# Expert stage of a four-layer block: shared and routed experts in one program block, 16-bit one-hots, an eight-slot ring for the last loads, and five of sixteen tiles weighed by TensorE

### What is the reference?

```python
def _L1_ffn_ref(hidden_states, gate_w, shared_gate_w, w13, w2, se_gate_up_w, se_down_w):
    ...
    gu = x @ se_gate_up_w.T
    shared = silu(gu[:, :I_sh]) * gu[:, I_sh:] @ se_down_w.T          # I_sh = 704
    shared = shared * sigmoid(x @ shared_gate_w.T)
    probs = softmax(x @ gate_w.T)                                     # 60 experts
    weights, sel = top_k(probs, 4)
    cw = zeros((M, 60)).at[arange(M)[:, None], sel].add(weights)
    # for every expert e, summed:
    #   acc + cw_e * ((silu(x @ w13_e.T[:, :176]) * (x @ w13_e.T)[:, 176:]) @ w2_e.T)
    return (shared + sparse)
x = x + _L1_ffn_ref(_layernorm(x), ...)
```

### What does the change do?

The one-hots, the indices and the column numbers that they are compared with are 16-bit, the one-hots in a tile of their own; each index is stored twice in a row, and the compare runs over pairs. The two subtractions ahead of the exponentials move from the end of the first block into the second, to the fifth step of the shared expert, and the exponentials on ScalarE with them, to the sixth. The second and the third block become one block, with one set of PSUM banks, so that no barrier stands between them, and all 16 row loads are issued in one loop; two waits at the end of GpSimd's part go. At the end, the results are loaded into eight slots in the place of the routed weights. Tiles 5, 7, 9, 11 and 13 are weighed by TensorE: four multiplications of the results by diagonal matrices of the token's weights, which VectorE writes while the shared expert runs, are summed in PSUM, and VectorE adds the sum to the residual once. Each of these tiles changes places with its successor in the order of work.

```diff
-    iota = sb("d_iota", [P, MOE])
+    iota = sb("d_iota", [P, MOE], BF16)
...
-    top_f = sb("d_top_f", [P, TILES, 8])
+    top_b = sb("d_top_b", [P, TILES, 8, 2], BF16)
+    hot = sb("d_hot", [P, TILES, MOE_TOP, MOE], BF16)
...
-            greatest = top_l[:, :, 0:1]
-            nc.vector.tensor_tensor(top[:, :, :], top_l[:, :, :], greatest.to_broadcast([P, TILES, 8]), ALU.subtract)
-            nc.vector.tensor_tensor(logits[:, :, 0:MOE], logits[:, :, 0:MOE], greatest.to_broadcast([P, TILES, MOE]),
-                                    ALU.subtract).then_inc(s["lready"], 1)
...
+    ON_PE = (5, 7, 9, 11, 13)
+    weights_of = g["ctxT"][:, :, :].rearrange("p c t -> p (c t)")[:, 0:len(ON_PE) * MOE_TOP * P].rearrange(
+        "p (m k t) -> p m k t", k=MOE_TOP, t=P)
+    HIDDEN_AHEAD = 3
...
-            for n in range(ROWS_AHEAD):
+            for n in range(ROW_SLOTS):
...
-            pool.wait_ge(s["scattered"], 16 * HALF * MOE_TOP)
-            pool.wait_ge(s["scattered_late"], 16 * HALF * MOE_TOP)
-
-        @block.tensor
-        def _(pe):
+
+    def shared_on_tensor(pe):
...
-        @block.scalar
-        def _(act):
-            act.wait_ge(s["lready"], 1)
-            nc.scalar.activation(pr[:, :, 0:MOE], logits[:, :, 0:MOE], ACT.Exp)
-            nc.scalar.activation(pr[:, :, MOE], logits[:, :, MOE], ACT.Exp, scale=-1.0)
-            nc.scalar.activation(top[:, :, :], top[:, :, :], ACT.Exp).then_inc(s["exp_done"], 1)
+    def shared_on_scalar(act):
             for n in range(STEPS):
+                if n == SH_CHUNKS - 1:
+                    act.wait_ge(s["lready"], 1)
+                    nc.scalar.activation(pr[:, :, 0:MOE], logits[:, :, 0:MOE], ACT.Exp)
+                    nc.scalar.activation(pr[:, :, MOE], logits[:, :, MOE], ACT.Exp, scale=-1.0)
+                    nc.scalar.activation(top[:, :, :], top[:, :, :], ACT.Exp).then_inc(s["exp_done"], 1)
                 shared_silu(act, n, psU[:, n % 2])
...
             def one_hot(k):
-                return nc.vector.tensor_tensor(chosen[:, :, k, :], top_f[:, :, k:k + 1].to_broadcast(wide_shape),
-                                               iota[:, :].unsqueeze(1).to_broadcast(wide_shape), ALU.is_equal)
+                def by_twos(table):
+                    return table.rearrange("p i (e z) -> p i e z", z=2)
+
+                return nc.vector.tensor_tensor(by_twos(hot[:, :, k, :]),
+                                               by_twos(iota[:, :].unsqueeze(1).to_broadcast(wide_shape)),
+                                               top_b[:, :, k, :].unsqueeze(2).to_broadcast([P, TILES, MOE // 2, 2]), ALU.is_equal)
+
+            def differences():
+                greatest = top_l[:, :, 0:1]
+                nc.vector.tensor_tensor(top[:, :, :], top_l[:, :, :], greatest.to_broadcast([P, TILES, 8]), ALU.subtract)
+                nc.vector.tensor_tensor(logits[:, :, 0:MOE], logits[:, :, 0:MOE], greatest.to_broadcast([P, TILES, MOE]),
+                                        ALU.subtract).then_inc(s["lready"], 1)
...
-                    link(nc.vector.tensor_tensor(mask[:, :, :], chosen[:, :, 0, :] if k == 1 else mask[:, :, :], chosen[:, :, k, :], ALU.add))
+                    link(nc.vector.tensor_tensor(mask[:, :, :], hot[:, :, 0, :] if k == 1 else mask[:, :, :], hot[:, :, k, :], ALU.add))
...
-                    last = nc.vector.tensor_tensor(chosen[:, :, k, :], chosen[:, :, k, :], slot_of[:, :, :], ALU.mult)
+                    last = nc.vector.tensor_tensor(chosen[:, :, k, :], hot[:, :, k, :], slot_of[:, :, :], ALU.mult)
...
+            def spread_weights(m):
+                for k in range(MOE_TOP):
+                    nc.vector.tensor_scalar(weights_of[:, m, k, :], ident[:, :], top[:, ON_PE[m], k:k + 1], None, ALU.mult)
+
+            pieces = (earlier_tiles, blocks_of_experts, rows_of_tokens, rows_of_choices, differences, probabilities)
+            pieces += tuple((lambda m=m: spread_weights(m)) for m in range(len(ON_PE)))
...
-    sc = ctx.enter_context(ExitStack())
-    psX = sc.enter_context(nc.psum_tensor("d_psX", [P, 2, BLK], F32))
-    psH = sc.enter_context(nc.psum_tensor("d_psH", [P, 2, BLK], F32))
-    psY = sc.enter_context(nc.psum_tensor("d_psY", [P, 2, BLK], F32))
-    psS = sc.enter_context(nc.psum_tensor("d_psS", [P, 1, BLK], F32))
-    RING = 4
-    results = g["ctxT"][:, :, :].rearrange("p c t -> p (c t)").rearrange("p (r k d) -> p r k d", r=RING, k=MOE_TOP)
+    psX, psH, psY, psS = psU[:, 0], psU[:, 1], psD, ranks[:, 0:1, :]
+    RING = SLOTS
+    results = wide[:, :, 0:MOE_TOP * DIM].rearrange("p r (k d) -> p r k d", k=MOE_TOP)
     ring = [s[f"in{r}"] for r in range(RING)]
     before_ring = [16 * (-(-(BLOCKS - r) // SLOTS)) for r in range(RING)]
+
+    order = list(range(TILES))
+    for i in ON_PE:
+        order[i], order[i + 1] = i + 1, i
+    steps_of = {i: 1 if i in ON_PE else MOE_TOP for i in order}
+    combined_by = {i: sum(steps_of[o] for o in order[:n + 1]) for n, i in enumerate(order)}
+
+    def loaded(i):
+        return before_ring[i % RING] + 16 * (i // RING + 1)
...
-            for n in range(ROWS_AHEAD, ROW_SLOTS):
-                load_rows(sp, n, place(n % SLOTS, n // SLOTS))
...
-            for i in range(TILES + RING):
-                if i >= RING:
-                    sp.wait_ge(s["combined"], MOE_TOP * (i - RING + 1))
-                if i < TILES:
-                    sp.dma_start(results[:, i % RING, :, :], by_token[i]).then_inc(ring[i % RING], 16)
-                if i >= RING:
-                    sp.dma_start(g["out"][i - RING, :, :], resid[:, i - RING, :]).then_inc(s["stored"], 16)
+            for i in range(RING):
+                sp.dma_start(results[:, i % RING, :, :], by_token[i]).then_inc(ring[i % RING], 16)
+            for n, i in enumerate(order):
+                sp.wait_ge(s["combined"], combined_by[i])
+                if i + RING < TILES:
+                    sp.dma_start(results[:, i % RING, :, :], by_token[i + RING]).then_inc(ring[i % RING], 16)
+                sp.dma_start(g["out"][i, :, :], resid[:, i, :]).then_inc(s["stored"], 16)

...
+                    pe.wait_ge(s["added"], BLKS)
...
+            for m, i in enumerate(ON_PE):
+                pe.wait_ge(ring[i % RING], loaded(i))
+                if m >= 2:
+                    pe.wait_ge(s["combined"], combined_by[ON_PE[m - 2]])
+                for k in range(MOE_TOP):
+                    last = nc.tensor.matmul(psY[:, m % 2, 0:DIM], weights_of[:, m, k, :], results[:, i % RING, k, :],
+                                            start=(k == 0), stop=(k == MOE_TOP - 1))
+                last.then_inc(s["weighed"], 1)
...
-                dve.wait_ge(ring[i % RING], before_ring[i % RING] + 16 * (i // RING + 1))
+                if i in ON_PE:
+                    m = ON_PE.index(i)
+                    dve.wait_ge(s["weighed"], m + 1)
+                    nc.vector.tensor_tensor(resid[:, i, :], psY[:, m % 2, 0:DIM], resid[:, i, :], ALU.add).then_inc(s["combined"], 1)
+                    return
+                dve.wait_ge(ring[i % RING], loaded(i))
                 for k in range(MOE_TOP):
                     if k:
-                        dve.wait_ge(s["combined"], i * MOE_TOP + k)
+                        dve.wait_ge(s["combined"], combined_by[i] - MOE_TOP + k)
                     nc.vector.scalar_tensor_tensor(resid[:, i, :], results[:, i % RING, k, :], top[:, i, k:k + 1], resid[:, i, :],
                                                    ALU.mult, ALU.add).then_inc(s["combined"], 1)
 
+            dve.wait_ge(s["added"], BLKS)
             for n in range(STEPS, LATE_STEPS):
                 shared_hidden(dve, n, late_banks(n))
                 if n - STEPS >= HIDDEN_AHEAD - 1:
-                    combine(n - STEPS - HIDDEN_AHEAD + 1)
+                    combine(order[n - STEPS - HIDDEN_AHEAD + 1])
             shared_added(dve, LATE_STEPS, psS)
             dve.wait_ge(s["added"], BLKS + 1)
-            for i in range(SH_CHUNKS - HIDDEN_AHEAD + 1, TILES):
+            for i in order[SH_CHUNKS - HIDDEN_AHEAD + 1:]:
```

More of the change, by code:

```diff
@@ L1391, in stage_experts @@
         "slots_ready expert_ready expert_moved scattered scattered_late sw_in up_done silu h_ready down_done added "
-        "passed x_tr x_back b_up b_silu b_h b_main b_down b_y combined stored").split()}
+        "passed x_tr x_back b_up b_silu b_h b_main b_down b_y weighed combined stored").split()}
     layer, tiles_done = 3, 3 * TILES
@@ L1550, in stage_experts @@
     LATE_STEPS = STEPS + SH_CHUNKS
-    HIDDEN_AHEAD = 4
+    ON_PE = (5, 7, 9, 11, 13)
+    weights_of = g["ctxT"][:, :, :].rearrange("p c t -> p (c t)")[:, 0:len(ON_PE) * MOE_TOP * P].rearrange(
+        "p (m k t) -> p m k t", k=MOE_TOP, t=P)
+    HIDDEN_AHEAD = 3
     RANKED = 1
@@ L1605, in shared_added, with shared_on_sync @@
         last.then_inc(s["added"], 1)
-    with nc.Block() as block:
-        @block.sync
-        def _(sp):
+    def shared_on_sync(sp):
```

(32 more changed lines are left out.)

### What does the profiler show before the change?

One profiled execution on the slowest core, in us unless ns is written; L12 is line 12 of the kernel. 1 busy time (PEld: TensorE's weight loads), 2 busy tenths in 40 slices (PEclk: granted clock), 3 DMA queues, 4 the chain that ended last, 5 costly groups with the idle time before them and its releaser, 6 DMA issues. The chain is left out here.

```text
span 1695.5 us, 34364 instructions
## 1 busy us (share of the span) xinstructions
PE 1438.1 (85%) x11642; PEld 983.7 (58%) x11642; DVE 1301.5 (77%) x2889; ACT 879.2 (52%) x1436; POOL 403.3 (24%) x654
## 2 busy tenths in 40 slices
PE   4577988999877888888878888888999799999992
PEld 3233356677764555555545555555755588888882
DVE  7989678777868999999989999999782134443337
ACT  6312311211127999989889999999321133333330
POOL 0023013322324311111111111111017634444440
PEclk9699989999998999999999999999999999999996
DMA  4130399001026999999999999999223275587768
GB/s 124 72 127 0 75 303 108 14 13 20 14 72 144 169 177 187 175 186 177 190 151 198 174 197 176 196 161 168 73 93 146 102 234 173 172 263 232 263 213 251
DMA packets 546238, 253.52 MB, mean 150 GB/s; under 512 B 465553, under 2 KB 529170, under 8 KB 544690
## 3 DMA queue, kind: packets, MB, share of 16 engines
q1 hardware_dynamic: 520482, 222.84, 64.0%
q0 software_dynamic: 8976, 24.65, 3.8%
q10 hardware_dynamic: 16640, 4.20, 1.5%
HBM read 131.47 MB, written 59.10 MB: 112 GB/s over the span
## 5 line engine op out<-in xcount | busy, mean ns | idle before, releaser
L1292 DVE TENSOR_SCALAR_CACHE_REDUCE c_scores<-c_psS,c_sq 128x1024 f32<-128x1024 f32 x256 | 313.9, 1279 | 14.5 <-PE c_psS L1096 14.1
L1292 DVE TENSOR_SCALAR_CACHE_REDUCE ctxT<-c_psS,c_sq 128x1024 f32<-128x1024 f32 x256 | 313.3, 1276 | 2.4 <-ACT c_counts L1260 1.4
L1096 PE MATMUL c_psS<-c_kh,c_qh 48*128 48x512 bf16 x1024 | 201.6, 395 | 106.3 <-DVE c_scores L1292 55.1
L1260 ACT ACTIVATE c_counts<-ctxT,c_row 128x2048 int16<-128x2048 f32 x128 | 255.7, 1998 | 18.8 <-DMA c_countsD<-c_counts 14.3
L1260 ACT ACTIVATE c_counts<-c_scores,c_row 128x2048 int16<-128x2048 f32 x128 | 255.7, 1998 | 10.4 <-DMA c_countsD<-c_counts 7.1
L1125 PE MATMUL c_psO<-c_countsD,c_vh 128*32 128x128 f16 x3072 | 214.4, 220 | 0.0
L1191 POOL TENSOR_SCALAR c_row<-c_row 128x1 f32<-128x1 f32 x256 | 73.9, 289 | 545.8 <-DVE c_scores L1292 281.4
L1857 PE MATMUL d_psH<-d_colsT,d_wide 128*128 128x128 f32 x1476 | 185.2, 276 | 0.1
L1125 PEld LDWEIGHTS c_psO<-c_countsD,c_vh 128*32 128x32 f16 x3072 | 183.6, 97 | 0.0
L1937 DVE TENSOR_TENSOR d_b_hidden<-d_b_gate,d_psH 128x128 f32<-128x128 f32 x123 | 35.4, 288 | 180.9 <-ACT d_b_gate L1914 180.9
L1857 PEld LDWEIGHTS d_psH<-d_colsT,d_wide 128*128 128x128 f32 x1476 | 173.4, 188 | 0.6 <-issue 0.5
(11 more groups left out here) (273 smaller groups left out, 2255.7 us busy)
## 6 DMA issues: line engine op xcount, KB each, us to landing
d_wide<-in_wide_d SPq DMA_DIRECT2D x123, 624.0 KB
d_xn_all<-sorted_x SPq DMA_DIRECT2D x123, 130.0 KB, 3.7
sorted_x<-zeros SPq DMA_DIRECT2D x1, 15744.0 KB, 62.3
ctxT<-sorted_y SPq DMA_DIRECT2D x16, 512.0 KB
c_qh<-c_qT SPq DMA_DIRECT2D x14, 384.0 KB, 5.5
keys<-pk_packed ACTq DMA_DIRECT2D x16, 256.0 KB, 3.3
c_qT<-c_staged SPq DMA_DIRECT2D x16, 256.0 KB, 2.9
c_countsD<-c_counts SPq DMA_TRANSPOSE x256, 4.2
```

The lines of the kernel that those rows point to most:

```text
L1096: nc.tensor.matmul(psS[:, half, r * BLK:(r + 1) * BLK], qh[rows, q, u, i * P:(i + 1) * P], kh[rows, q, u, half * BLK:(half + 1) * BLK], st ...
L1260: nc.scalar.activation(counts[:, j % RING, :], score_row(j), ACT.Exp, bias=row[:, j % RING, 2:3], scale=-1.0, accum_out=sums[:, q, place:p ...
L1292: nc.vector.tensor_scalar(score_row(j)[:, half * HALFW:(half + 1) * HALFW], psS[:, half, :], sq[:, q, i, u:u + 1], None, ALU.mult, ALU.min ...
```

### What were the times without the change?

| what | value |
|---|---|
| time, median of 3 (lowest to highest) | 1695.84 us (1694.85 to 1697.18) |
| the profiled execution's own time; its span | 1697.28 us; 1695.5 us |
| busy, share of the span | TensorE 85%, VectorE 77%, ScalarE 52%, GpSimd 24% |
| last instruction of the first block on VectorE | 1233.81 us, for 1.15 us; with the one before it from 1233.60 us |
| shared expert on TensorE, main part | 1235.28 us to about 1344.5 us |
| scatters by expert on GpSimd: first, last | 1264.94 us, 1346.37 us (0.96 us busy each, 1.27 us apart) |
| first row loads issued; median time of such a load from issue to landing | 1348.90 us; 3.7 us |
| a 128x1024 operation of two 16-bit tiles on VectorE, in the product-key layer | 0.69 us |
| a 128x256 copy from PSUM on VectorE at the end of the row blocks | 0.41 us |
| last multiplication of the row blocks ends | about 1650.2 us |
| first load of the last 16 issued | 1654.64 us |
| first and last weighing of a result | 1659.86 us, 1692.9 us |

### What happened to the run time?

Faster: a run takes 0.9% less time than it did.

The changed kernel takes 1681.65 us (median of 4, 1679.59 to 1683.05) beside 1695.34 us for the kernel before on the same chip (median of 4, 1694.47 to 1697.18): a ratio of 0.991 with a 95% interval of 0.9894 to 0.9925, 13.7 us less. The span of the profiled execution went from 1695.5 to 1681.1 us.

The account below looks back on a forecast made before the run. The prediction took VectorE's chain as the limit up to the scatters, the barrier between blocks, TensorE in the row blocks, and VectorE with DMA near at the end; 3 + 2 + 7 = 12 us gave 1684 us, range 1679 to 1690 us.

Parts of the forecast that it names:

- 3 us ahead of the scatters: Start of the expert stage, up to GpSimd's scatters: shorter VectorE work was counted as 3 us saved.
- 2 us at the barrier: Between the shared and routed blocks: without the barrier TensorE was to start about 2 us earlier.
- 7 us at the end: Last weighing and stores: five tiles moved off VectorE, with DMA coming near as a limit, counted as 7 us saved.
- 7.7 us off VectorE's work: End: five tiles go from four VectorE operations of 0.49 us to one addition of about 0.41 us, 7.7 us less.
- the first tile start 1 us earlier: End of the kernel: the first tile's weighing was to begin about 1 us earlier.
- 10.5 MB at 349 GB/s: End: DMA transfers take 30 us from 1656 us, ending about 1686 us; weighing and store of 4 us partly follow.
- VectorE's chain decides: Up to the scatters: GpSimd waits for row numbers until 1264.45 us, so what VectorE's chain saves moves everything behind it.
- compares and mask additions: Ahead of the scatters: four compares and three mask additions in 16 bits should save about 3 us.
- another 1.4 us: Start of the shared expert's block: moving the subtractions takes about 1.4 us off.
- the discount that brought 4.4 us down to 3: Ahead of the scatters: not all savings count, as the shared expert's first product now ends last; 3 us counted.
- The feared holding back of stores by outstanding loads: End: eight outstanding loads hold stores back, part of the 1700 us case; slower by over 0.2% had chance 0.02.
- TensorE at half clock: End: TensorE does its five tiles in some 4 us each, part of the 1700 us case; slower had chance 0.02.

### Why was the prediction right, and which of its terms were mis-sized?

The forecast was 1684 us, in a range of 1679 to 1690 us; measured were 1681.65 us, 13.7 us below the kernel before. Its sum was 3 us ahead of the scatters, 2 us at the barrier and 7 us at the end; the traces show 4.6, 3.7 and 7.4 us.

**The main cause.** Half of the gain is the end of the kernel: from the request of the first of the last 16 loads to the end of the last weighing it took 38.76 us before and 31.39 us after. Of these 7.4 us, 1.3 us lie ahead of the first weighing, which begins 3.90 us after the request instead of 5.22 us; the traces show one hidden product less ahead of it, and no run takes this alone. The other 6.05 us lie in the weighing itself, 33.54 us before and 27.49 us after, and they need two parts of the change together, the eight slots (buffers that the last results are loaded into) and the five tiles weighed by TensorE. With eight slots but no tile on TensorE the weighing took 33.57 us: VectorE weighed without a pause for 10 us after DMA had nearly nothing left to do. With five tiles on TensorE but four slots it took 34.12 us, with DMA at 259 to 275 GB/s in the middle of it and VectorE waiting for loads. Neither step alone gains anything. With six slots it took 29.58 us, and with four slots the order of the tiles made next to no difference (33.85 us).

**The end: 7 us forecast, 7.4 us measured, with a condition left out.** The forecast took 7.7 us off VectorE's work, let the first tile start 1 us earlier, and held a total against it, 10.5 MB at 349 GB/s, for 30 us. The earlier start was right (1.3 us), and so was VectorE without a pause before. What it never asked is whether loads follow fast enough when slots come free only one by one. With eight slots they do, and VectorE's only long wait is the 1.97 us for TensorE's last tile, about as much as is missing between 7.7 and 6.05 us. With four they don't, and nothing is gained. So the eight slots, read as a detail of the change, are as necessary as the TensorE tiles, and that the forecast came out without them in the reasoning is in part luck. The trace before had a sign of it: 222 to 279 GB/s in each 4 us from 1660 to 1676 us, although every slot was loaded again as soon as it was free. DMA itself was faster than counted, 381 to 384 GB/s and not 349.

With four slots the limit is a round and not DMA alone: in the run with the tiles in order, 5.0 us from the request of a load to TensorE's start and then 3.7 to 3.8 us of TensorE, at a granted clock of 0.50, stand in it one after the other. The runs don't separate the few slots from TensorE's slow weighing.

**Ahead of the scatters: 3 us forecast, 4.6 us measured.** That VectorE's chain decides was right: GpSimd's scatters start 4.6 us earlier, and everything behind them moves. The size of the 16-bit operations was right too: the compares went from 1.12 to 0.62 us each, and going back to 32 bits alone costs 3.42 us, against about 3 us forecast for compares and mask additions. The Trainium skill, in VectorE: DVE Perf Modes, section What auto-detection actually checks, says that a two-tensor operation runs at twice the rate if every tensor is 16-bit with a step of 1; the trace agrees with 0.62 against 1.12 us for 960 elements, a fixed part included. Moving the subtractions was to give another 1.4 us, and what failed was the discount that brought 4.4 us down to 3: the first product of the shared expert was expected to end last and to eat part of the gain, at the pace it had before. It kept that pace only with the longer idle time ahead of the block. Without the subtractions there, TensorE idled 1.16 us instead of 2.34 us, its granted clock stayed at 1.00 where it had been 0.50 (1.2 GHz of 2.4 GHz) from 1237 to 1239 us, and its first 16 products took 7.11 us instead of 8.80 us. With the subtractions put back, the stretch grew by 2.38 us: 1.18 us for the subtractions and 1.17 us for the hidden product that waits for the slower TensorE. So moving 1.2 us of VectorE's work was worth twice that once the compares were short; with 32-bit compares, which hide TensorE's slow start, it is worth 1.19 us (31.10 to 29.91 us).

**The barrier: 2 us forecast, 3.7 us measured.** From the request of the first rows to TensorE's first product on them it took 5.77 us before, 2.07 us after, and 5.76 us with the barrier alone put back. The mechanism was right; the term was mis-sized because the landing time of such a load was taken as 3.7 us, the median over all 123 row loads, where the first 12 loads of the kernel before landed in 2.3 us (their median), and the changed kernel's TensorE started 2.07 us after the request.

**What took no part.** The row blocks, from TensorE's first product to the request of the last 16 loads, took 300.0 us before and 300.4 us after. The feared holding back of stores by outstanding loads gave no loss: their median from request to landing rose from 4.6 to 5.9 us, but the store behind the last weighing takes 2.1 us in both traces. TensorE at half clock did appear, a granted clock of 0.50 from 1660 to 1662 us and again from 1674 to 1676 us, the second time on the path: the last of its tiles took 3.41 us after an idle time of 2.95 us, where the one before took 1.97 us.

### What carries over to other kernels?

An engine that runs without a pause is a limit, but not the only one: before its saving is counted, work out how fast its inputs could come if it were quicker, from the number of buffers and one buffer's round: the time from a freed buffer to landed data, and the time that the engine which takes over the work holds it. Bytes over full bandwidth don't tell this. If a second limit lies close to the first, either step alone looks worthless (33.57 and 34.12 us here, 33.54 us before), and only the pair pays (27.49 us).

Compare traces by stretches between events when the layers ahead vary; here the short ones repeated to 0.3 us where medians moved by one or two. Split a stretch further where a step of the change acts on its beginning alone: the 1.3 us that the kernel with eight slots alone gained at the end were an earlier start of the weighing and not the slots. And when a step shortens TensorE's idle time, look up the granted clock behind it: the products that follow may get quicker too, as 16 of them did here (8.80 to 7.11 us).

### What was not expected of the hardware?

With eight loads of 512 KB asked for in advance, and stores of 128 KB between them, DMA moved 381 to 384 GB/s for 24 us. With four it moved 259 to 275 GB/s from 1656 to 1664 us, though its share of busy time there still read 0.93 to 0.94 (1.09 with eight). So a share near 1 is no proof that DMA is at its full rate; the GB/s column has to be read with it. Four slots don't fix the rate either: the kernel before moved 339 to 353 GB/s with them from 1676 to 1688 us, with VectorE freeing a slot every 1.96 us. The Trainium skill, in DMA: Bandwidth & Descriptors, section Where 436 GB/s comes from, gives about 358 GB/s, half of what two cores share, as what binds transfers between a core and its memory, and in the same place calls a measured 425 GB/s near the rate of the fabric. The 381 to 384 GB/s here, loads and stores together, lie between the two: with this one core at work the lower figure was no limit.

A barrier between blocks cost 3.7 us here, while at the start of the same expert stage VectorE had only 0.32 us idle ahead of the next block. In the kernel before, SyncE had issued its four row loads by 1350.66 us, and TensorE started 4.0 us later. What takes the time, GpSimd's end or SyncE's, no run tells apart.
